# Depthwise convolution as matmuls: input row tiles shifted by half a block, two tiles per output block in place of three

**Profile.** One profiled execution on the slowest core, in us unless ns is written; L12 is line 12 of the kernel. 1 busy time (PEld: TensorE's weight loads), 2 busy tenths in 40 slices (PEclk: granted clock), 3 DMA queues, 4 the chain that ended last, 5 costly groups with the idle time before them and its releaser, 6 DMA issues.

```text
span 303.9 us, 9135 instructions; the slowest of 8 cores (299.4 to 303.9 us)
## 1 busy us (share of the span) xinstructions
PE 229.6 (76%) x2215; PEld 148.8 (49%) x2215; DVE 248.7 (82%) x982; ACT 231.6 (76%) x647; POOL 184.5 (61%) x392
## 2 busy tenths in 40 slices
PE   0004565587999999999778889978898787878771
PEld 0001222237999999747655545535554453333220
DVE  2859899981267998875889999998999999998875
ACT  2377889981499899975888898967898878876662
POOL 8832121449999881061235776767678768777773
PEclk9999958997999999999999999989999999999998
DMA  6982511640556653095000100001010100000011
GB/s 153 269 264 40 191 23 25 208 154 2 157 198 213 214 202 132 11 332 214 1 4 0 39 33 5 36 36 37 2 38 36 39 35 36 24 16 35 37 37 69
DMA packets 13458, 27.31 MB, mean 90 GB/s; under 512 B 4617, under 2 KB 6431, under 8 KB 13407
## 3 DMA queue, kind: packets, MB, share of 16 engines
q1 hardware_dynamic: 13407, 26.74, 27.2%
HBM read 21.81 MB, written 4.93 MB: 88 GB/s over the span
## 4 chain that ended last, share of the span: by engine, by line
DVE 34%; PE 29%; issue 24%; ACT 3%; DMA 3%; SPq 3%; DVEq 2%; POOL 0%; ACTq 0%; POOLq 0%
PE PS L1340 18%; DVE work L1248 16%; DVE stats L1036 4%; PE PS L1425 4%; DMA hs<-xb 3%; DVE stats L1177 2%; DVE mi L1220 2%; PE PS L1374 1%; DVE mx L1208 1%; PE PS L1415 1%; DVE XN L1171 1%; ACT hs L773 1%; ACT work L912 1%; DVE mv L1189 1%; SPq L451 1%
## 5 line engine op out<-in xcount | busy, mean ns | idle before, releaser
L894 ACT ACTIVATE work<-PS,wsel 128x128 f32<-128x128 f32 x256 | 81.5, 369 | 17.4 <-PE PS L1417 16.0
L1248 DVE SCALAR_TENSOR_TENSOR work<-PS,wsel,work 128x128 f32<-128x128 f32 x256 | 84.3, 342 | 10.8 <-PE PS L1417 2.9
L1415 PE MATMUL PS<-weh,XN 128*128 128x512 f16 x128 | 48.8, 381 | 22.2 <-DVE work L1248 21.9
L1340 PE MATMUL PS<-toep,XN 128*128 128x48 f16 (+1 forms) x1152 | 55.5, 214 | 1.6 <-DVE XN L1085 1.6
L1340 PEld LDWEIGHTS PS<-toep,XN 128*128 128x128 f16 x1152 | 55.4, 102 | 1.9 <-issue 1.9
L1416 PE MATMUL PS<-wel,XN 128*128 128x512 f16 x128 | 48.8, 381 | 0.0
L1417 PE MATMUL PS<-weh,XN 128*128 128x512 f16 x128 | 48.7, 380 | 0.0
L680 POOL TENSOR_TENSOR work<-work 128x512 f32<-128x512 f32 x31 | 39.3, 1268 | 3.4 <-ACT work L894 2.7
L1415 PEld LDWEIGHTS PS<-weh,XN 128*128 128x128 f16 x128 | 12.4, 97 | 42.7 <-issue 35.1
L1305 PE MATMUL PS<-XN,perm 128*128 128x512 f16 x40 | 18.3, 458 | 13.6 <-DVE XN L1080 6.0
L912 ACT ACTIVATE work<-XN,nmr,rstd 128x128 f32<-128x128 f32 x64 | 28.0, 504 | 0.0
(11 more groups left out here) (163 smaller groups left out, 566.4 us busy)
## 6 DMA issues: line engine op xcount, KB each, us to landing
toep<-tap_table SPq DMA_DIRECT2D x64, 169.8 KB
hs<-xb SPq DMA_DIRECT2D x10, 512.0 KB, 7.1
XN<-xt SPq DMA_DIRECT2D x8, 512.0 KB, 8.9
y<-work SPq DMA_DIRECT2D x15, 256.0 KB, 2.0
raw<-expert_w SPq DMA_DIRECT2D x1, 512.0 KB
tap_table<-toep SPq DMA_DIRECT2D x2, 238.0 KB, 5.1
hs<-xb SPq DMA_DIRECT2D x1, 320.0 KB, 3.6
tap_table<-work SPq DMA_DIRECT2D x16, 14.9 KB, 1.9
```

The costliest lines, as they stand in the source:

```text
L894: ins = a.activation(ys[:, r, e * C:(e + 1) * C], PY[2 * (r % 2) + 1][:, e * C:(e + 1) * C], ACT.Copy, scale=wsel[:, n % TD, r, HALF + e:H ...
L1248: v.scalar_tensor_tensor(out=acc[:, n % OD, r], in0=PY[2 * (r % 2)][:, e * C:(e + 1) * C], scalar=wsel[:, n % TD, r, e:e + 1], in1=acc[:, ...
L1340: ins = p.matmul(into[:, :, :, lo:hi], XN[:, c, xl, s * WB:s * WB + NBLK], taps[:, :, :, u:u + hi - lo, wl], start=t == 0, stop=t == len(t ...
L1415: p.matmul(bank, hi, wh[s], start=True, stop=False)
```

**Timings so far.**

| what | before |
|---|---|
| time, median of 3 runs | 304.89 us (304.85 to 304.94) |
| span of the profiled execution, slowest core | 303.9 us |
| spans of all cores | 299.4 to 303.9 us |
| busy PE, DVE, ACT, POOL | 229.6, 248.7, 231.6, 184.5 us |
| convolution matmuls (L1340) on the chain of waits | 70.72 to 126.26 us, 1152 of them |
| the 42 fillers (L1425) behind them | 9.06 us |
| first PE transpose of the third stage | 135.17 us |
| ScalarE's waits for convolution matmuls | 11.3 us in 6 waits, longest 6.2 us |
| mean granted TensorE clock, 70 to 80 us; 80 to 130 us | 0.83; 1.00 |

**Task.**

```
B, H, W, C = 4, 128, 128, 128
n   = layernorm_over_C(x)                          # eps 1e-6
gA, gB = sigmoid(circular_conv7x7(n, gate_A)), sigmoid(circular_conv7x7(n, gate_B))
b   = circular_conv7x7(n, B_kernel) * gB           # depthwise, per channel
a   = A_kernel placed at the origin * gA           # zero but in a 7x7 corner
h   = exp(heinsen scan of 8 equal steps (a, b))    # log space, softplus
x   = x + h @ W_out + b_out
x   = x + top-2-of-8 mixture of experts(layernorm_over_C(x))   # 128x128 experts, expert and router biases
```

**Modification.** The row tiles begin four rows above the first output block (`LEAD`), not eight. A tile then reaches from the middle of one output block to the middle of the next, so that an 8-row block with its 3 rows of halo on either side (14 rows) lies in two tiles and not in three. `RB` falls from 10 to 9, and with it the LN steps from 11 to 10 (`SETUP_STEPS`, the steps in which VectorE scales no slot, from 8 to 7). Each channel's nine matmuls, three of 128 columns and six of 48, become six of 112 columns. Columns per channel stay 672.

```diff
-RB = HB + 2
+RB = HB + 1
+LEAD = BH // 2
...
-EDGE = RB // 2
+EDGE = (RB + 1) // 2
...
-        SETUP_STEPS = 8
+        SETUP_STEPS = 7
...
-            above = (0, BH - RAD, BH, 0)
-            own = (1, 0, BH, RAD)
-            below = (2, 0, RAD, RAD + BH)
+            upper = (0, 1, BH, 0)
+            lower = (1, 0, BH - 1, BH - 1)
             parts = ((0, 0), (0, 1), (1, 0))
...
-                terms = [(own, *parts[0]), (own, *parts[1])]
-                terms += [(rows, *part) for rows in (above, below) for part in parts]
-                terms += [(own, *parts[2])]
+                terms = [(rows, *part) for rows in (upper, lower) for part in parts]
                 for t, ((s, lo, hi, u), xl, wl) in enumerate(terms):
                     ins = p.matmul(into[:, :, :, lo:hi], XN[:, c, xl, s * WB:s * WB + NBLK],
-                                   taps[:, :, :, u:u + hi - lo, wl], start=t == 0, stop=t == len(terms) - 1)
+                                   taps[:, :, :, u:u + hi - lo, wl], start=t == 0, stop=t == len(terms) - 1,
+                                   skip_group_check=True)
...
-        rows = around(H, row0 - BH, RB * BH)
+        rows = around(H, row0 - LEAD, RB * BH)
...
-        inner = padded[BH:BH + ROWS, RAD:RAD + W].reshape(HB, BH, PAIRS, 2, BW, C)
+        inner = padded[LEAD:LEAD + ROWS, RAD:RAD + W].reshape(HB, BH, PAIRS, 2, BW, C)
```

More of the change, by code:

```diff
@@ L57, in metaformer_half_image @@
     LN_EXP_SET = 6
-    U0 = BH - RAD
     NU = 2 * RAD + BH
@@ L1484 @@
         main = main.transpose(1, 4, 2, 0, 3, 5).reshape(KP, RB * PAIRS, C)
-        edge = padded[:, W:W + EDGE_W].reshape(2, EDGE, BH // SH, SH, EDGE_W, C).transpose(2, 0, 4, 3, 1, 5)
+        edge = np.zeros((2 * EDGE * BH, EDGE_W, C), x.dtype)
+        edge[0:RB * BH] = padded[:, W:W + EDGE_W]
+        edge = edge.reshape(2, EDGE, BH // SH, SH, EDGE_W, C).transpose(2, 0, 4, 3, 1, 5)
         edges = np.zeros((BH // SH, PW16, SH, EDGE, C), x.dtype)
@@ L1488 @@
         xb = np.concatenate([edges.reshape(KP, EDGE, C), main], axis=1)
-        inner = padded[BH:BH + ROWS, RAD:RAD + W].reshape(HB, BH, PAIRS, 2, BW, C)
+        inner = padded[LEAD:LEAD + ROWS, RAD:RAD + W].reshape(HB, BH, PAIRS, 2, BW, C)
         xt = inner.transpose(0, 3, 2, 4, 1, 5)[:, :, :, ::-1, ::-1].reshape(NBLK, NPX, C)
-        xcorner = padded[BH - RAD:BH - RAD + CORNER_H, 0:CORNER_W].reshape(CORNER_H * CORNER_W, C)
+        xcorner = padded[LEAD - RAD:LEAD - RAD + CORNER_H, 0:CORNER_W].reshape(CORNER_H * CORNER_W, C)
         maps.append({"xb": np.ascontiguousarray(xb), "xt": np.ascontiguousarray(xt),
```

**Estimate beforehand.** ScalarE was taken to bound both stages on the path, LN steps and convolution: 304.9 - 4.9 - 2.7 = 297.3 us, 8 times in 10 between 294.8 and 299.8; faster by over 0.2% with chance 0.94.

**Effect.** The kernel now needs 2.6% less time.

| what | before | after |
|---|---|---|
| time, median | 304.91 us (304.85 to 305.15, 4 runs) | 297.86 us (296.32 to 298.70, 4 runs) |
| ratio after to before, 95% interval | | 0.9744 (0.9689 to 0.9799) |
| span of the profiled execution, slowest core | 303.9 us | 294.8 us |
| spans of all cores, their mean | 299.4 to 303.9, 301.6 us | 290.1 to 294.8, 292.4 us |
| busy PE, DVE, ACT, POOL | 229.6, 248.7, 231.6, 184.5 us | 222.7, 243.8, 226.1, 183.0 us |

The profiled execution after was the fastest of its four: the mean core took 292.4 us in it and 293.0 to 294.2 us in the other three. In this comparison the kernel before stayed within 0.3 us and the changed one spread over 2.4 us; beside the later runs the kernel before spread over 1.5 us in ten executions (303.85 to 305.30 us) and over 2.5 us in twelve (304.27 to 306.80 us), so the wider spread is not the change's alone.

The account below looks back on a forecast made before the run.

Parts of the forecast that it names:

- One LN step goes, 4.9 us: LN steps before the convolution: one step where ScalarE scales six slots goes, set-up work stays; convolution starts 4.9 us sooner.
- TensorE would gain 6.4 us, ScalarE lets 2.7 us of it through: Convolution: six matmuls would save TensorE 6.4 us; ScalarE's pace near 3.27 us per chunk leaves 2.7 us, from its waiting.
- The third stage is not touched: Third stage, behind the convolution: claimed unchanged, so it adds no term to the sum.
- The lower clock as a way to the other side: Less densely busy TensorE gets a lower clock through convolution into experts: some 9 us more, near 306 us; slower, chance 0.04.
- the two foreseen parts: LN steps, 4.9 us off the start of the convolution, and the convolution itself, 2.7 us.

**Why the total was right and its parts were not.**

The time was forecast at 297.3 us and measured at 297.86 us; that it came so close is in part luck, as two errors cancelled. The main cause is shown: the LN step (a step of the first stage, which normalises one row tile) that went. With the shorter LN stage alone and the old nine matmuls, the kernel took 299.33 us against 304.91 us (ratio 0.9843, 0.9778 to 0.9909), and on the mean core the convolution started 4.5 us sooner and the third stage was 1.7 us shorter; with the six matmuls alone on the old tiles, 303.41 us (ratio 0.9942, 0.9920 to 0.9963). Below, the stretch is the time from the first convolution matmul to the first transpose of the third stage.

- **One LN step goes, 4.9 us.** The mechanism was right, the size a little too large: the convolution starts 4.2 us earlier on the mean of the cores (69.5 to 65.2 us). On the slowest core before, from the last but one step with six slots on, ScalarE's steps began 4.63, 5.34, 4.25 and 3.45 us apart and the convolution 9.16 us behind the last; after, from the last step with six slots on, 4.62, 4.96 and 3.55 us and then 9.62 us: 22.75 us in place of 26.83. The stage lost one interval of 4.6 us (5.34 and 4.25 became 4.96), but its last part took 0.5 us longer. One thing that moved into it is set-up work for the corner of the decay (0.59 us of VectorE); whether that is the whole 0.5 us was not tried.
- **TensorE would gain 6.4 us, ScalarE lets 2.7 us of it through.** This held in kind and size. The stretch fell by 2.5 us on the mean (63.8 to 61.3), and ScalarE's pace was 3.22 us per chunk, forecast 3.27 (from a pair of chunks put at 6.78 us, 6.77 in its rows). With all table loads behind the fourth chunk left out, the stretch was 60.4 to 60.6 us on every core while the matmuls took only 48.4 us; with ScalarE's absolute values left out as well it fell to 58.2 us. At full clock ScalarE got its first chunk 0.46 us sooner, forecast 0.5. But not all of the gain was ScalarE's waiting for TensorE, as the forecast had it: these waits fell by 1.4 us on the mean core (10.1 to 8.6), and its waits for VectorE by another 0.8 us (1.3 to 0.6). TensorE's own figure was a little too slow: 384 ns per channel forecast, 366 ns measured (2.93 us for the 8 channels of a chunk where nothing stops it), so that it could have gained 7.4 us. The 434 ns that it was worked out from held matmuls at the lower clock; at full clock the nine took 424 ns (3.39 us per chunk).
- **Not seen: the tap table.** The prediction named ScalarE as the only limit behind TensorE. SyncE issues four loads per chunk, 48 in a row in 40.09 us on one core, 3.34 us per chunk (3.25 us where no issue is held up). Before, at 3.39 us per chunk, this never showed. Now TensorE waits 1.9 to 3.5 us per core for it, mostly hidden, since there are buffers between it and ScalarE; the stretch without these loads was 0.8 us shorter on the mean. On the slowest core of the profiled execution the stretch was 64.5 us, as before: a first chunk at the lower clock cost 1.45 us, and a wait of 2.88 us, with the lower clock again behind it, most of the rest. That wait was not the issues' doing, which kept to 3.25 us per chunk: the chunk of the table landed 6.9 us behind its last issue, the seven before it 3.9 to 4.3 us. Why it was late stays open.
- **"The third stage is not touched": this step failed.** Its instructions are the same, its time is not: 168.3 us became 165.9 us on the mean. In the kernel before, one 128x4 subtraction of VectorE was held for 1.26 us behind a GpSimd addition on all eight cores, after it on none. With the six matmuls alone on the old tiles it was held on all eight, and with the new tiles and nine matmuls on none. Eight VectorE instructions more in the kernel before, whose results nothing reads, also ended the hold. So it ends when VectorE's stream of instructions is displaced (the changed kernel has 967 of them in all, the kernel before 982, with the eight more 990), and it does not need the new tiles. Those eight brought further pauses, though, and cores without a spell at the lower clock in the middle of this stage gained only 0.4 us by them (167.36 to 166.94 us on the mean). The change brought such cores from 167.4 us (three of them) to 165.7 us (seven), 1.6 us: on the slowest core the shorter subtraction is 1.1 us and two pauses of VectorE that went 0.43 us, which is nearly all of it. The other 0.7 us of the mean is the spells: five cores before had one (168.7 to 169.0 us) and one after (167.1 us). Fewer spells are not shown to be the change's doing, as with the new tiles and nine matmuls five cores had one (167.0 to 167.1 us against 165.7 to 165.8).
- **The lower clock as a way to the other side.** It did not last, but it came: on the slowest core for some microseconds at the start of the convolution (0.57 granted over the first 4 us) and again behind the long wait for the table.

Why the sum still fitted: an unforeseen 2.4 us was gained on the mean core, and 0.7 and 0.2 us less came from the two foreseen parts, so the mean core gained 9.1 us in the profiled executions and not 7.6. But the profiled execution of the changed kernel was the fastest of four, and the metric is the slowest core. Over all executions the mean core went from 301.4 us (ten executions of the kernel before) to 293.3 us (four), 8.1 us; the slowest core lay 1.6 us above the mean core before and 2.9 us after. So the metric gained 7.05 us. The unforeseen gain and the wider gap between the cores cancelled, and that is luck. Why the cores lie further apart was not tried; with the new tiles and nine matmuls, where no core waits for the table, the gap was 2.8 us too.

**What to carry to other kernels.**

When the engine that limits a stage gets faster, list every other thing that runs once per chunk, the issuing of the loads on the DMA queue too, and compare their periods: here 3.39 us hid both 3.25 us of issues (3.34 us on the mean) and 3.22 us of ScalarE. A stage whose instructions do not change is still not a constant of the sum when an engine's instruction count ahead of it changes, and single cores can spend a spell at the lower clock there in one execution and not in another; compare it, stage by stage and core by core, before a gain is credited to the edit. A change that removes a whole step from a chain is worth the period of the very step that goes (here 4.6 us), less what the steps that stay then lose (here 0.5 us).

**What was not expected of the hardware.**

- Matmuls of 112 columns, each with a weight load of its own, followed each other every 61.0 ns at 2.4 GHz (48 in 2.93 us); a mix of one third 128 and two thirds 48 columns every 47.1 ns (72 in 3.39 us). The columns per channel are the same, 672, so three matmuls fewer were worth 58 ns per channel, some 19 ns each. The Trainium skill, TensorE: Matmul & The Clock Gate, section "Back-to-back issue gap", gives about 81 ns sustained for 128 columns. No row here has 128 columns alone; a line through the two spacings (112 columns, and 74.7 on the mean of the mix) gives some 67 ns for 128, an estimate. That does not agree with the 81 ns, and the measurement decides.
- SyncE takes 0.74 us to issue one 169.8 KB load of many short rows, and the next follows 0.05 to 0.1 us behind. Single issues took up to 1.5 us. Whether the issue itself or the transfers behind it set this pace was not tried; the DMA engines were 0.6 busy at 210 GB/s. In the changed kernel a chunk of four such loads landed 3.2 to 6.9 us behind its last issue.
- In all six cores of three executions on which TensorE stood 2.2 to 3.0 us in the middle of the convolution, a spell at the lower clock began within 1.3 us of the end of that wait, and the 48 matmuls of the next chunk took 4.1 to 4.4 us and not 2.9.
- VectorE pauses of 0.15 to 0.26 us that wait for nothing shown turn up at the same instructions on each core that was looked at, and elsewhere once eight instructions are added ahead. One of them cost over 1 us through the operation that it made late.
- The convolution starts up to 3 us apart on the cores of one execution (68.0 to 70.7 us before, 63.5 to 66.7 us after). The difference is there by the second LN step with six slots (19.4 to 21.9 us before, 18.9 to 21.8 us after), and which core is late changes from one execution to the next.
